# Attention scores of a fused cross-attention and mixture-of-experts block: one fp32 product each, or two float32r products over stacked high and low parts

## The chip, the cores and the metric

The kernel runs on the 8 cores of one Trainium2 chip. Each core takes 4 of the 32 batches and all of the weights; the cores exchange nothing. The metric is the device time of the slowest core in microseconds, the median over runs of the whole program. A core has a TensorE (PE in the rows), a VectorE (DVE), a ScalarE (ACT), a GpSimd (POOL) and a SyncE (SP), which here only issues DMAs.

## The reference

For each batch, x is 256 tokens by 256 features and the context is 77 keys by 128 features. Sixteen heads of 16 features attend over the context; then comes a feed-forward part with a shared branch of 256 hidden features and 8 experts of 128, of which the router picks two a token.

```python
q = (layernorm(x) @ Wq + bq); k = ctx @ Wk + bk; v = ctx @ Wv + bv     # 16 heads of 16
attn = softmax(q_h @ k_h.T / 4)                                        # per head: 256 x 77
x = x + tanh(g_xattn) * (concat(attn @ v_h) @ Wo + bo)
h = layernorm(x)
shared = (silu(h @ shared_gate) * (h @ shared_up)) @ shared_down
coef = top-2 of softmax(h @ router), all other experts 0
routed = sum over e: coef_e * ((silu(h @ gate_e) * (h @ up_e)) @ down_e)
x = x + tanh(g_ffn) * (routed + shared)
```

All is float32.

## The kernel before

Each engine runs one list of steps, written out by hand at the end of its block, and meets the others through semaphores. A step is named after what it does and numbered by batch b (0 to 3), then by part. No engine leaves its order: a step that waits holds back all steps behind it on that engine.

**Attention of a batch.** `norm_stats` and `norm` on DVE, with `inv_std1` on POOL between them, give the normalised rows xh. `turn_x` on PE transposes them, `x_out` on DVE copies them out, `queries` on PE makes the projection into bank ps_a, and `queries_out` on ACT writes qT with the bias. Keys are made once for all batches: `turn_ctx`, `ctx_out`, `keys` on PE, `keys_out` on DVE (bias and scale), and per batch `keys_spread` on POOL, which writes kbd: the keys of 8 heads laid out block by block along 616 columns, each head's rows masked to its own block. kbd has two buffers, one for even and one for odd batches. A score step `scores(b, s)` is one fp32 product of 128 queries with 308 columns of kbd, 4 heads; eight steps make a batch. A fp32 product shows as two records of matmul in the trace. Each is followed by `maxima(b, s)` on DVE and `exps(b, s)` on ACT (four exponentials of 77 columns), and two banks of ps_s alternate, so scores(b, s) waits for exps(b, s-2).

The probabilities are turned by PE (`turn_p(b, t, c)`), copied by ACT and DVE (`probs_out`), and multiplied with the spread values vbd in `attend(b, t)`, twice per batch. vbd is filled once by twelve DMAs that SyncE issues when both `values_out` steps of ACT have run. `normalise`, `turn_o`, `attended_out`, `out_proj` and `residual` finish the batch's attention.

**Feed-forward of a batch.** `norm2_stats` (DVE), `inv_std2` (POOL), `norm2` (DVE), `turn_x2` (PE), `x2_hi` (ACT) and `x2_lo` (DVE) give x2T as a high float32r part and a low one. The ten chunks of `gate_up(b, m)` make 12 products of 256 columns each, three for each of two rows of weights and two of weights' kinds: high by high, high by low, low by high. `gate_tanh`, `gate`, `hidden`, `weighted`, `hidden_hi` and `hidden_lo` bring a chunk to its two parts, and `down(b, m)` makes its six products. `route`, `top2`, `coefs` and `turn_coefs` find the two experts.

**Weights' parts.** The feed-forward weights come in six pieces of 128x1280 (numbers 0 to 5: gate, gate, up, up, down, down), the sixth into the first's room once that is free. ACT rounds each to float32r (`weights_hi(n)`), and the rest is made by `weights_lo(n)`: piece 0 on DVE, pieces 1 to 5 on POOL. `gate_up(0, 0)` waits for the low parts of the four gate and up pieces, and the first `gate_tanh` for all six.

```python
DVE_PIECES = (0,)
...
def weights_lo(n):                       # on DVE; the same on POOL
    dve.wait_ge(w_fhi, n + 1)
    V.tensor_tensor(ffn_pieces[n][2], ffn_whole[:, n % N_WHOLE], f32(ffn_pieces[n][1]), ALU.subtract
                    ).then_inc(w_flo_dve, 1)
```

Lines that the rows name: L302 `queries`, L310 `keys`, L330 `scores`, L349 `turn_p`, L362 `attend`, L371 `turn_o`, L381 `out_proj`, L393 `turn_x2`, L428 `gate_up`, L450 `down`, L502 `queries_out`, L705 `norm2`, L758 `gate` on DVE, L777 `weights_lo` on DVE, L855 `biased` (adds the gained bias to x, POOL), L868 `keys_spread`, L884 `weighted`, L889 `hidden_lo`, L894 `weights_lo` on POOL, L216 the vbd copies.

## Time and profile before

| what | value |
|---|---|
| median of 3 runs | 185.81 us (185.75 to 186.93) |
| the profiled execution's own time | 186.1 us |
| span of its core 0 (the timelines and windows are of this core) | 183.5 us |
| spans of all cores | 180.8 to 183.5 us |
| PE busy | 165.0 us (90% of the page's span, 183.3 us) |
| DVE, ACT, POOL busy | 95.4, 87.4, 100.3 us |

The span runs from the first to the last instruction of a core; 2.6 us of the execution lie around it. Busy time is an average over two very different stretches, so it is to be read by stage. "Granted clock" is TensorE's clock as a share of its full speed.

### The profile page before, as it was taken

The page shows a single profiled execution, that of the slowest core. Times are in us where ns is not written, and L with a number is a line of the kernel's source. Part 1 is how long each engine was busy: PE and PEld are TensorE (multiplying, and loading weights), DVE is VectorE, ACT ScalarE, POOL GpSimd, SP SyncE. Part 2 cuts the span into 40 slices and gives each one's busy share as a digit, 9 for nine tenths or more (in the row PEclk, how much of TensorE's full clock was granted, in tenths as well). Part 3 has the DMA queues.
Part 4 walks back from the last instruction along what each step waited for, and adds up shares of the span by engine and source line. Part 5 has one row for each costly group of instructions (what it writes and reads, how often), then busy time and mean ns, then how long its engine had stood idle before and what let it go on. Part 6 is the DMA issues. An engine that isn't in the chain of part 4 may idle for free.

```text
span 183.3 us, 3524 instructions; the slowest of 8 cores (180.8 to 183.5 us)
## 1 busy us (share of the span) xinstructions
PE 165.0 (90%) x1196; PEld 151.8 (83%) x1196; DVE 95.4 (52%) x290; ACT 87.4 (48%) x270; POOL 100.3 (55%) x119
## 2 busy tenths in 40 slices
PE   0399949888599999999999999999999999999982
PEld 0366738757499998998999999999999999999982
DVE  0363855945456634167754545577542745453511
ACT  2115988855163437537176545385333353424240
...
PEclk9999999999789999999999999999999999999999
...
GB/s 112 216 304 341 147 37 250 14 0 0 0 4 2 216 13 4 2 0 2 5 2 213 20 57 0 4 0 2 205 87 2 0 4 0 132 156 3 0 0 57
DMA packets 5755, 11.96 MB, mean 65 GB/s; under 512 B 688, under 2 KB 4203, under 8 KB 5227
## 3 DMA queue, kind: packets, MB, share of 16 engines
...
## 4 chain that ended last, share of the span: by engine, by line
PE 70%; POOL 7%; DVE 2%; issue 1%; ACT 0%; ACTq 0%
PE ps_gu L428 31%; PE ps_d L450 14%; PE ps_c L362 6%; PE ps_s L330 6%; PE ps_c L381 3%; POOL wd L894 3%; PE ps_b L349 2%; PE ps_a L302 2%; POOL wu L894 2%; PE ps_a L393 1%; PE ps_c L349 1%; POOL h L889 1%; DVE xh L635 1%; PE ps_a L409 1%; PE ps_a L407 1%
## 5 line engine op out<-in xcount | busy, mean ns | idle before, releaser
L889 POOL TENSOR_TENSOR h<-ffn_whole,h 128x256 fp32r<-128x256 f32 x40 | 29.2, 741 | 37.1 <-ACT h L565 37.1
L428 PE MATMUL ps_gu<-x2T,wg 128*128 128x256 f32 x240 | 37.0, 290 | 0.0
L450 PE MATMUL ps_d<-wd,h 128*128 128x256 f32 x240 | 34.9, 288 | 0.5 <-POOL h L889 0.4
L428 PE MATMUL ps_gu<-x2T,wu 128*128 128x256 f32 x240 | 35.1, 282 | 0.0
L512 ACT ACTIVATE pr<-ps_s,mx 128x77 f32<-128x77 f32 x128 | 30.1, 343 | 6.6 <-DVE mx L655 6.6
L450 PEld LDWEIGHTS ps_d<-wd,h 128*128 128x128 f32 x240 | 30.5, 188 | 1.9 <-ACT h L565 0.8
L428 PEld LDWEIGHTS ps_gu<-x2T,wg 128*128 128x128 f32 x240 | 31.5, 189 | 0.4
L428 PEld LDWEIGHTS ps_gu<-x2T,wu 128*128 128x128 f32 x240 | 31.4, 189 | 0.0
L884 POOL TENSOR_TENSOR ffn_whole<-ffn_whole 128x256 f32<-128x256 f32 x32 | 23.5, 744 | 13.7 <-DVE ffn_whole L766 9.7
L758 DVE SCALAR_TENSOR_TENSOR ffn_whole<-ffn_whole,ps_gu 128x256 f32<-128x256 f32 x31 | 13.0, 419 | 27.6 <-ACT ffn_whole L550 27.4
L550 ACT ACTIVATE ffn_whole<-ps_gu 128x256 f32<-128x256 f32 x31 | 11.9, 384 | 25.6 <-PE ps_gu L428 25.6
L330 PE MATMUL ps_s<-kbd,qT 128*128 128x308 f32 x64 | 21.8, 444 | 1.9 <-ACT pr L512 1.9
L565 ACT CAST h<-ffn_whole 128x256 fp32r<-128x256 f32 x40 | 15.9, 413 | 15.5 <-POOL ffn_whole L884 9.4
L362 PEld LDWEIGHTS ps_c<-vbd,pT 128*128 128x128 f32 (+1 forms) x160 | 19.5, 188 | 2.5 <-DVE pT L665 2.1
L362 PE MATMUL ps_c<-vbd,pT 128*128 128x136 f32 (+1 forms) x160 | 20.1, 279 | 1.4 <-DVE pT L665 1.4
L766 DVE TENSOR_TENSOR ffn_whole<-ps_gu,ffn_whole 128x256 f32<-128x256 f32 x40 | 16.8, 421 | 8.7 <-POOL h L889 4.3
L655 DVE TENSOR_REDUCE mx<-ps_s 128x4 f32<-128x308 f32 x32 | 14.6, 471 | 7.3 <-PE ps_s L330 7.0
L868 POOL TENSOR_TENSOR kbd<-kt,consts 128x616 f32<-128x616 f32 x8 | 10.9, 1377 | 9.4 <-PE ps_s L330 5.6
L330 PEld LDWEIGHTS ps_s<-kbd,qT 128*128 128x128 f32 x64 | 11.0, 199 | 4.4 <-ACT pr L512 2.1
L876 POOL TENSOR_TENSOR ffn_whole<-ffn_whole 128x256 f32<-128x256 f32 x9 | 6.6, 732 | 10.6 <-ACT ffn_whole L555 10.5
L349 PE MATMUL ps_b<-consts,pr 128*128 128x128 f32 (+1 forms) x48 | 8.3, 284 | 0.9 <-ACT pr L512 0.9
L381 PE MATMUL ps_c<-wo,oT 128*128 128x256 f32 x32 | 7.7, 382 | 0.7 <-ACT oT L527 0.7
...
## 6 DMA issues: line engine op xcount, KB each, us to landing
...
```

What stands on the lines that cost most here:

```text
L330: mm(ps_s[:, s % 2, 0:HALF], qT[:, m, t * P:(t + 1) * P], kbd[:, b % 2, m, h * HALF:(h + 1) * HALF], start=True, stop=True).then_inc(a_s, 1)
L349: last = nc.tensor.transpose(p_bank(c)[0:rows, n * P:(n + 1) * P], pr[:, t, m, i * P:i * P + rows], ident)
L362: last = mm(ps_c[:, m * VW:(m + 1) * VW], pT[0:rows, t, at], vbd[0:rows, i, :, m, b], start=(i == 0), stop=(i == NB - 1))
L381: last = mm(ps_c[:, t * D:(t + 1) * D], oT[:, m, t * P:(t + 1) * P], wo[:, m], start=(m == 0), stop=(m == KD - 1))
L428: last = mm(ps_gu[:, n_ch % 2, at:at + S], w2[:, w, k, m * P:(m + 1) * P], x2T[:, b % 2, a, k], start=(n == 0), stop=(n == 3 * KD - 1))
L450: last = mm(ps_d[:, t * D:(t + 1) * D], h2[:, n_ch % HBUF, a, t * P:(t + 1) * P], wd[:, w, m], start=(m == 0 and n == 0 and t == 0), stop= ...
L512: last = nc.scalar.activation(pr[:, t, m, at:at + LK], ps_s[:, s % 2, j * LK:(j + 1) * LK], ACT.Exp, bias=mx[:, s, j:j + 1])
L565: nc.scalar.copy(h2[:, n_ch % HBUF, 0], hf[:, n_ch % HBUF]).then_inc(f_hhi, 1)
L655: V.tensor_reduce(mx[:, s], ps_s[:, s % 2, 0:HALF].rearrange("p (j k) -> p j k", j=HPS), AX.X, ALU.max, negate=True).then_inc(a_mx, 1)
L766: V.tensor_tensor(hf[:, n_ch % HBUF], ps_gu[:, c, S:2 * S], sg[:, c], ALU.mult).then_inc(f_h, 1)
L884: G.tensor_tensor(v, v, coef_rows[:, b % 2, m - NSH], ALU.mult).then_inc(f_hc, 1)
L889: G.tensor_tensor(h2[:, n_ch % HBUF, 1], hf[:, n_ch % HBUF], f32(h2[:, n_ch % HBUF, 0]), ALU.subtract).then_inc(f_hlo, 1)
```

## The change

The scores go from fp32 to float32r, in a form that keeps the low parts. Queries are split into a high part (`queries_hi`, ACT) and the rest (`queries_lo`, DVE), and stacked over the 128 rows: 64 rows hold the high part of four heads, 64 the low part of the same four. Keys are split likewise (`keys_hi`, ACT; `keys_lo`, DVE), from a projection whose weights are laid out so that each group of four heads appears twice over the rows; it takes four products in place of two, and wk's load doubles to 256 KB. `keys_spread(b, g)` writes, for a group g of four heads, the high parts in both halves and the low parts in both halves, with the scale in the mask. A score step is then two float32r products of 308 columns with the same queries: first with the spread high keys, then with the low ones. kbd has one buffer, and from batch 1 on keys_spread(b, g) waits for the last score of the batch before with that group. The step s of a batch is now t = s // 4, g = s % 4.

The low part of weight pieces 0 and 2, the first and the third, is made on DVE, each in four steps of 320 columns, `weights_lo(n, c)`; POOL keeps 1, 3, 4 and 5. All four engines have new orders. The diff shows the functions and the beginning of each order, and PE's end; the line "..." marks what is left out. `maxima`, `exps` and `attend` compute what they did. At POOL's end, `hidden_lo(3, 6)` now comes ahead of `weighted(3, 8)`.

```diff
--- before.py
+++ after.py
...
 HALF = GW // 2
+QG = HEADS // 4
+HG = HEADS // QG
...
-        qT = sb("qT", [P, KD, S])
-        kt = sb("kt", [P, B, KD, LK])
-        kbd = sb("kbd", [P, 2, KD, GW])
+        qs = sb("qs", [P, QG, S], F32R)
+        kt = sb("kt", [P, B, 2, QG, LK])
+        kbd = sb("kbd", [P, 2, QG, HALF], F32R)
...
-        DVE_PIECES = (0,)
+        DVE_PIECES = (0, 2)
+        LO_STEPS = 4
...
-                    sp.wait_ge(w_flo_dve, 1)
+                    sp.wait_ge(w_flo_dve, LO_STEPS)
...
 
                 pe.wait_ge(w_bvr, 1)
                 pe.wait_ge(l_wo, 16)
+                pe.wait_ge(a_klo, 3)
                 for m in range(KD):
                     last = mm(ps_gu[:, 0, 0:D], bv_rows[:, m], wo[:, m], start=(m == 0), stop=(m == KD - 1))
                 last.then_inc(w_bvwo, 1)
...
                         last = mm(ps_a[:, m * S:(m + 1) * S], wq[:, k, m * P:(m + 1) * P], xT[:, k],
                                   start=(k == 0), stop=(k == KD - 1))
-                    last.then_inc(a_q, 1)
+                last.then_inc(a_q, 1)
 
             def keys():
+
                 pe.wait_ge(a_cT, 1)
                 pe.wait_ge(l_wk, 16)
-                for m in range(KD):
-                    mm(ps_s[:, m, 0:B * LK], wk[:, m * P:(m + 1) * P], cT[:].rearrange("p b k -> p (b k)"),
+                for g in range(QG):
+                    mm((ps_gu if g // 2 else ps_s)[:, g % 2, 0:B * LK], wk[:, g], cT[:].rearrange("p b k -> p (b k)"),
                        start=True, stop=True).then_inc(a_k, 1)
 
             def values(h):
...
                 last.then_inc(a_v, 1)
 
             def scores(b, s):
-                t, m, h = s // (2 * KD), s // 2 % KD, s % 2
-                if s in (0, 2):
-                    pe.wait_ge(a_qT, KD * b + m + 1)
-                    pe.wait_ge(a_kbd, KD * b + m + 1)
+                t, g = s // QG, s % QG
+                if t == 0:
+                    pe.wait_ge(a_qlo, 2 * b + g % 2 + 1)
+                    pe.wait_ge(a_kbd, QG * b + g + 1)
                 if b > 0 or s > 1:
                     pe.wait_ge(a_exp, NSTEP * b + s - 1)
-                mm(ps_s[:, s % 2, 0:HALF], qT[:, m, t * P:(t + 1) * P], kbd[:, b % 2, m, h * HALF:(h + 1) * HALF],
-                   start=True, stop=True).then_inc(a_s, 1)
+                for n in range(2):
+                    last = mm(ps_s[:, s % 2, 0:HALF], qs[:, g, t * P:(t + 1) * P], kbd[:, n, g], start=(n == 0), stop=(n == 1))
+                last.then_inc(a_s, 1)
 
             def turn_p(b, t, c):
 
...
                 nc.scalar.copy(vn[:, :, :, 2 * h:2 * h + 2, 0:DK].rearrange("k j m b d -> k (j m) b d"),
                                bank[0:LK].rearrange("k (b n d) -> k n b d", b=2, d=DK)).then_inc(a_vn, 1)
 
-            def queries_out(b, m):
-                act.wait_ge(a_q, KD * (b + 1))
+            def keys_hi(g):
+                act.wait_ge(a_k, g + 1)
+                act.wait_ge(l_small, 16)
+                nc.scalar.activation(kt[:, :, 0, g].bitcast(F32R),
+                                     (ps_gu if g // 2 else ps_s)[:, g % 2, 0:B * LK].rearrange("p (b k) -> p b k", b=B),
+                                     ACT.Identity, bias=bk[:, g:g + 1]).then_inc(a_khi, 1)
+
+            def queries_hi(b, h):
+
+                act.wait_ge(a_q, b + 1)
                 if b == 0:
                     act.wait_ge(l_small, 16)
                 else:
                     act.wait_ge(a_s, NSTEP * b)
-                nc.scalar.activation(qT[:, m], ps_a[:, m * S:(m + 1) * S], ACT.Identity, bias=bq[:, m:m + 1]
-                                     ).then_inc(a_qT, 1)
+                own = slice(h * ROWS, (h + 1) * ROWS)
+                for m in range(KD):
+                    last = nc.scalar.activation(qs[own, 2 * m + h], ps_a[own, m * S:(m + 1) * S], ACT.Identity,
+                                                bias=bq[own, m:m + 1])
+                last.then_inc(a_qhi, 1)
 
             def exps(b, s):
                 t, m, h = s // (2 * KD), s // 2 % KD, s % 2
...
             def x_out(b):
                 dve.wait_ge(a_xTp, b + 1)
                 if b > 0:
-                    dve.wait_ge(a_q, KD * b)
+                    dve.wait_ge(a_q, b)
                 V.tensor_copy(xT[:].rearrange("p a b -> p (a b)"), ps_a[:]).then_inc(a_xT, 1)
 
-            def keys_out(m):
-                dve.wait_ge(a_k, m + 1)
-                dve.wait_ge(l_small, 16)
-                V.tensor_scalar(kt[:, :, m], ps_s[:, m, 0:B * LK].rearrange("p (b k) -> p b k", b=B),
-                                bk[:, m:m + 1], SCALE, ALU.add, ALU.mult).then_inc(a_kt, 1)
+            def keys_lo(g):
+                dve.wait_ge(a_khi, g + 1)
+                V.scalar_tensor_tensor(kt[:, :, 1, g],
+                                       (ps_gu if g // 2 else ps_s)[:, g % 2, 0:B * LK].rearrange("p (b k) -> p b k", b=B),
+                                       bk[:, g:g + 1], kt[:, :, 0, g], ALU.add, ALU.subtract).then_inc(a_klo, 1)
+
+            def queries_lo(b, h):
+
+                dve.wait_ge(a_qhi, 2 * b + h + 1)
+                own, other = (slice(n * ROWS, (n + 1) * ROWS) for n in (h, 1 - h))
+                for m in range(KD):
+                    last = V.scalar_tensor_tensor(qs[other, 2 * m + h], ps_a[own, m * S:(m + 1) * S], bq[own, m:m + 1],
+                                                  f32(qs[own, 2 * m + h]), ALU.add, ALU.subtract)
+                last.then_inc(a_qlo, 1)
 
             def maxima(b, s):
                 dve.wait_ge(a_s, NSTEP * b + s + 1)
...
                 rows = x1[:, b].rearrange("p a b -> p (a b)")
                 V.scalar_tensor_tensor(rows, ps_d[:], gains[:, 2:3], rows, ALU.mult, ALU.add).then_inc(f_acc, 1)
 
-            def weights_lo(n):
+            def weights_lo(n, c):
                 dve.wait_ge(w_fhi, n + 1)
-                V.tensor_tensor(ffn_pieces[n][2], ffn_whole[:, n % N_WHOLE], f32(ffn_pieces[n][1]), ALU.subtract
-                                ).then_inc(w_flo_dve, 1)
+                own = slice(c * FW // LO_STEPS, (c + 1) * FW // LO_STEPS)
+                V.tensor_tensor(ffn_pieces[n][2][:, own], ffn_whole[:, n % N_WHOLE, own], f32(ffn_pieces[n][1][:, own]),
+                                ALU.subtract).then_inc(w_flo_dve, 1)
 
             def invariants():
                 V.memset(eps[:], EPS).then_inc(w_zero, 1)
...
-            def keys_spread(b, m):
+            def keys_spread(b, g):
 
                 if b == 0:
-                    pool.wait_ge(a_kt, m + 1)
+                    pool.wait_ge(a_klo, g + 1)
                     pool.wait_ge(l_consts, 16)
-                elif b > 1:
-                    pool.wait_ge(a_s, NSTEP * (b - 1))
-                G.tensor_tensor(kbd[:, b % 2, m].rearrange("p (j k) -> p j k", j=HPM),
-                                kt[:, b, m].unsqueeze(1).broadcast_to([P, HPM, LK]),
-                                key_mask.unsqueeze(2).broadcast_to([P, HPM, LK]), ALU.mult).then_inc(a_kbd, 1)
+                else:
+                    pool.wait_ge(a_s, NSTEP * (b - 1) + QG + g + 1)
+                G.tensor_tensor(kbd[:, :, g].rearrange("p n (j k) -> p n j k", j=HG),
+                                kt[:, b, :, g].unsqueeze(2).broadcast_to([P, 2, HG, LK]),
+                                key_mask.unsqueeze(1).unsqueeze(3).broadcast_to([P, 2, HG, LK]), ALU.mult
+                                ).then_inc(a_kbd, 1)
 
...
+            turn_ctx(); keys(); turn_x(0); values(0); queries(0); bias_through_wo(); values(1); scores(0, 0)
+            scores(0, 1); scores(0, 2); scores(0, 3); turn_x(1); turn_p(0, 0, 0); scores(0, 4); queries(1)
+            scores(0, 5); turn_p(0, 0, 1); turn_p(0, 0, 2); scores(0, 6); scores(0, 7); turn_p(0, 1, 0)
+            attend(0, 0); scores(1, 0); scores(1, 1); turn_p(0, 1, 1); turn_p(0, 1, 2); scores(1, 2); attend(0, 1)
+            scores(1, 3); scores(1, 4); turn_o(0); out_proj(0); scores(1, 5); scores(1, 6); turn_p(1, 0, 0)
+            turn_p(1, 0, 1); turn_p(1, 0, 2); scores(1, 7); attend(1, 0); turn_x2(0); turn_p(1, 1, 0)
+            turn_p(1, 1, 1); turn_p(1, 1, 2); gate_up(0, 0); route(0); gate_up(0, 1); attend(1, 1); turn_coefs(0)
...
+            gate_up(3, 2); down(2, 9); gate_up(3, 3); down(3, 0); gate_up(3, 4); gate_up(3, 5); down(3, 1)
+            down(3, 2); gate_up(3, 6); gate_up(3, 7); down(3, 3); gate_up(3, 8); gate_up(3, 9); down(3, 4)
+            down(3, 5); down(3, 6); down(3, 7); down(3, 8); down(3, 9)
...
+            ctx_out(); gains_tanh(); keys_hi(0); keys_hi(1); keys_hi(2); keys_hi(3); values_out(0); wr_hi()
+            queries_hi(0, 0); queries_hi(0, 1); weights_hi(0); values_out(1); exps(0, 0); weights_hi(1)
+            exps(0, 1); exps(0, 2); weights_hi(2); probs_out(0, 0); exps(0, 3); exps(0, 4); weights_hi(3)
+            exps(0, 5); exps(0, 6); queries_hi(1, 0); exps(0, 7); probs_out(0, 1); queries_hi(1, 1); weights_hi(4)
+            exps(1, 0); exps(1, 1); weights_hi(5); exps(1, 2); attended_out(0); exps(1, 3); exps(1, 4)
+            probs_out(1, 0); exps(1, 5); exps(1, 6); exps(1, 7); x2_hi(0); probs_out(1, 1); gate_tanh(0, 0)
+            route_exp(0); gate_tanh(0, 1); hidden_hi(0, 0); hidden_hi(0, 1); coefs_out(0); gate_tanh(0, 2)
...
+            ones(); invariants(); norm_stats(0); norm(0); bv_spread(); gain_half(); keys_lo(0); keys_lo(1)
+            keys_lo(2); x_out(0); keys_lo(3); norm_stats(1); wr_lo(); queries_lo(0, 0); queries_lo(0, 1)
+            maxima(0, 0); bias_gained(); maxima(0, 1); maxima(0, 2); norm(1); weights_lo(0, 0); weights_lo(0, 1)
+            maxima(0, 3); x_out(1); maxima(0, 4); weights_lo(0, 2); weights_lo(0, 3); maxima(0, 5)
+            probs_out(0, 0, 1); maxima(0, 6); probs_out(0, 0, 2); maxima(0, 7); weights_lo(2, 0); queries_lo(1, 0)
+            norm_stats(2); queries_lo(1, 1); normalise(0, 0); maxima(1, 0); maxima(1, 1); probs_out(0, 1, 1)
+            probs_out(0, 1, 2); maxima(1, 2); weights_lo(2, 1); weights_lo(2, 2); weights_lo(2, 3)
+            normalise(0, 1); maxima(1, 3); maxima(1, 4); residual(0); maxima(1, 5); norm2_stats(0)
+            probs_out(1, 0, 1); probs_out(1, 0, 2); maxima(1, 6); maxima(1, 7); norm2(0); normalise(1, 0)
+            x2_lo(0); probs_out(1, 1, 1); probs_out(1, 1, 2); norm(2); norm_stats(3); gate(0, 0); top2(0)
...
+            values_zero(); inv_std1(0); keys_spread(0, 0); keys_spread(0, 1); inv_std1(1); keys_spread(0, 2)
+            keys_spread(0, 3); biased(0); biased(1); keys_spread(1, 0); keys_spread(1, 1); keys_spread(1, 2)
+            keys_spread(1, 3); weights_lo(1); weights_lo(3); weights_lo(4); weights_lo(5); keys_spread(2, 0)
+            keys_spread(2, 1); inv_std2(0); keys_spread(2, 2); keys_spread(2, 3); inv_std1(2); biased(2)
+            inv_std1(3); hidden_lo(0, 0); hidden_lo(0, 1); biased(3); gate(0, 3); weighted(0, 2); weighted(0, 3)
...
+    consts = np.concatenate([np.eye(P), SCALE * (row % ROWS // DK == np.arange(HG)), np.tile(np.arange(E), (P, 1))],
...
+    wk = np.tile(np.asarray(L0_xattn_Wk).reshape(DC, QG, 1, ROWS), (1, 1, 2, 1)).reshape(DC, QG * P)
```


## Rows read from the trace of the kernel before

**Rows 1.** The page's 40 slices: PE's busy tenths, and its granted clock in tenths.

```profile
PE   0399949888599999999999999999999999999982
...
PEclk9999999999789999999999999999999999999999
```

**Rows 2.** Windows of 10 us: busy time and count for each engine, then granted clock, DMA.

```profile
30.00:40.00 10.00, 8.43 (x54) 6.75 (x53) 7.08 (x21) 8.33 (x23) 9.29 (x8) 1.00 0.19 69
40.00:50.00 10.00, 7.40 (x44) 5.97 (x43) 5.01 (x15) 3.22 (x11) 7.11 (x5) 0.91 0.00 0
50.00:60.00 10.00, 10.00 (x80) 9.50 (x78) 6.24 (x28) 4.60 (x17) 3.90 (x4) 0.92 0.01 2
```

**Rows 3.** The chain of waits, in order of time: start, length, engine, tile, line.

```profile
43.37 2.89 POOL wd L894
...
49.09 2.05 PE ps_s L330 x4
51.14 0.69 PE ps_b L349 x4
...
52.62 2.95 PE ps_gu L428 x24
55.56 0.44 PE ps_c L349 x4
56.00 1.42 PE ps_gu L428 x12
...
66.97 0.22 PE ps_b L349 x2
67.19 1.04 PE ps_s L330 x4
```

**Rows 4.** Groups by line and shape: busy, mean ns, idle before and its releaser.

```profile
L758 DVE SCALAR_TENSOR_TENSOR ffn_whole<-ffn_whole,ps_gu 128x256 f32<-128x256 f32 x31 | 13.0, 419 | 27.5 <-ACT ffn_whole L550 27.4
...
L868 POOL TENSOR_TENSOR kbd<-kt,consts 128x616 f32<-128x616 f32 x8 | 10.9, 1380 | 9.6 <-PE ps_s L330 5.7 <-DVE kt L648 4.0
...
L894 POOL TENSOR_TENSOR wu<-ffn_whole,wu 128x1280 fp32r<-128x1280 f32 x2 | 5.8, 2898 | 0.0
...
L502 ACT ACTIVATE qT<-ps_a,small 128x256 f32<-128x256 f32 x8 | 3.6, 474 | 4.6 <-PE ps_a L302 4.1 <-PE ps_s L330 0.5
```

**Rows 5.** Timeline of PE, start and tail: start, length, line, operation, count.

```profile
8.30 2.42 PE L310 MATMUL ps_s<-cT,wk 128*128 128x308 f32 x4 [0.87 <-ACT cT L488]
...
28.48 2.49 PE L362 MATMUL ps_c<-vbd,pT 128*128 128x136 f32 x20
...
37.19 0.66 PE L371 MATMUL ps_b<-consts,on 128*128 128x128 f32 x4
38.52 1.99 PE L381 MATMUL ps_c<-wo,oT 128*128 128x256 f32 x8 [0.68 <-ACT oT L527]
...
174.04 3.99 PE L450 MATMUL ps_d<-wd,h 128*128 128x256 f32 x30
178.47 1.65 PE L450 MATMUL ps_d<-wd,h 128*128 128x256 f32 x12 [0.43 <-POOL h L889]
```

**Rows 6.** Timeline at 19 to 25 and at 116.5 us, DVE and POOL rows.

```profile
19.28 2.51 POOL L855 TENSOR_TENSOR x<-x,bo_gained 128x512 f32<-128x512 f32 x2 [3.80 <-DVE bo_gained L800]
...
20.69 2.44 DVE L777 TENSOR_TENSOR wg<-ffn_whole,wg 128x1280 fp32r<-128x1280 f32 x1
...
21.73 2.49 POOL L868 TENSOR_TENSOR kbd<-kt,consts 128x616 f32<-128x616 f32 x1
...
116.60 1.48 POOL L884 TENSOR_TENSOR ffn_whole<-ffn_whole 128x256 f32<-128x256 f32 x2
116.67 1.56 DVE L705 TENSOR_SCALAR x2h<-x,mv,rstd 128x256 f32<-128x256 f32 x2 [1.14 <-POOL rstd L843]
```

**Rows 7.** Timeline of SyncE's queue: the twelve vbd copies.

```profile
16.93 9.46 SPq L216 DMA_DIRECT2D vbd<-vn  x12
```

**Rows 8.** Timeline of PE on core 1, turn_x2(0).

```profile
46.85 0.66 PE L393 MATMUL ps_a<-consts,x2h 128*128 128x128 f32 x4 [2.08 <-DVE x2h L705]
```

187 lines of the change are left out of this document (79 added, 108 removed).

## The prediction

> **What bounds the kernel now.** I read the page's slices first. TensorE (PE) is busy in nine tenths or more of every slice from the eleventh on and ragged in the first ten, and the granted clock dips once, in the slice at 50 us [rows 1]. The windows say the same in numbers: PE is busy 7.4 to 8.4 us of each 10 up to 50 us, then 10.00 of 10 [rows 2]. So there are two regimes. From 52.62 us, the first gate_up, to the tail PE runs without a gap, and every microsecond taken off PE there comes off the time. Before that, attention of batches 0 and 1 is a chain over four engines. The chain of waits shows which link is last: the low parts of weight pieces on GpSimd (POOL), 2.89 us each [rows 3], then the reciprocal deviation that norm2(0) needs and that stands behind them in POOL's queue, then turn_x2(0) on PE. ScalarE (ACT) and VectorE (DVE) are half busy, so added work costs only where it stands in that chain.
>
> **Part 1, scores.** The chain gives four fp32 score records, two scores, 1.04 us: 0.52 a score. A float32r product of 256 columns costs 1.42/12 = 0.118 us [rows 3]. A changed score is two float32r products of 308 columns. Bounds: 0.118 each if the weight load sets the pace, and 0.118 x 308/256 = 0.142 if the columns do. I take 0.14, since columns were the larger load at 256 already, and get 0.28 a score, 0.24 less. The Trainium skill (TensorE: Matmul & The Clock Gate, Back-to-back issue gap) puts a lone product at its columns over 2.4 GHz plus about 2.5 ns; by that 308 columns are an estimated 131 ns, and 16 scores would save 0.3 us more. Sixteen scores (batches 2 and 3) lie in the dense stretch after the first gate_up: 16 x 0.24 = 3.8 us off. The four-group keys add two cold fp32 products ahead of turn_x(0) and 128 KB to wk's load; both are in the start, below.
>
> **Part 2, what is moved across the first gate_up.** Four transposes and the two of the small block (0.44 + 0.22 = 0.66 us) of turn_p(1,1) now come before it; the router's eight products (0.8 us, between turn_p's end at 51.83 and 52.62) come behind it [rows 3]. Net +0.2 us in the dense stretch. All scores of batch 1 stay ahead of it. The tail: PE now stands 0.43 us still for hidden_lo and a little more inside the 3.99 us for 30 products that need 3.55 [rows 5]. In the changed orders hidden_lo(3,6) stands ahead of weighted(3,8) on POOL and one more down ahead of the last gate_up, so most of that goes: -0.7 us, at best -0.9, at worst 0.
>
> **Part 3, the added work that is hidden.** keys_spread now runs sixteen times on 128x616 in place of eight, at 1.22 us undisturbed (mean 1.38) [rows 4]: +10 us on POOL, less 2.9 for the piece it loses. POOL stands at 7.1 of 10 us in the window at 40 and 3.9 in that at 50 [rows 2]. queries_hi is four ACTs a batch instead of two (0.47 each, 0.36 apart) [rows 4] and queries_lo four DVE operations at 0.42, taken from the nearest row of a DVE operation with one PSUM input. In batches 2 and 3 PE has gate_ups in between that cover them; uncovered, they cost 0.7 + 1.5 us a batch.
>
> **Part 4, the start, followed forward.** I went through the changed orders with the durations of the rows. The two extra cold key products (about 1.0 us each, two took 2.42 with their drain [rows 5]) are half repaid, since ctx_out no longer stands behind the load of small: the first queries are ready 0.6 us later. The two halves of queries_hi and queries_lo and bias_gained then put the first exps at 19.2 us, 1.8 later. ACT does weights_hi(0) ahead of values_out(1), which ends at 19.3 instead of 16.9. That wait matters: SyncE's twelve vbd copies hang on it and take 9.46 us to issue [rows 7], and behind them are x[2], x[3] and the sixth weight piece. They end at 28.8, and attend(0,0), at 28.48 before [rows 5], starts at 30.6; between 29.5 and 30.9 by how long they take to land. DVE reaches maxima(1,2) at 36.2 and is free at about 36.7.
>
> **Part 5, the step that decides.** There DVE has weights_lo(2,1), (2,2), (2,3), and only behind them normalise(0,1), for which turn_o(0), out_proj(0), residual(0), norm2(0) and turn_x2(0) wait in turn. POOL has weights_lo(1), (3), (4), (5) in one row from 31 us, each 2.9 us [rows 4], up to 43. All seven are operations with two SBUF inputs. What happens when such operations meet is in the trace. weights_lo(0) on DVE began at 20.69 under POOL's two `biased`, which ended at 21.79, and took 2.44 us, 1.34 beyond that end. POOL's keys_spread, begun at 21.73, took 2.49 instead of 1.22 [rows 6]. They took turns, whole instruction by whole instruction. At 116.6 two x2h operations met two POOL operations queued back to back: together they took 1.56 us, 0.8 each where one alone shows 0.4, while POOL's took 1.48 [rows 6]. So each DVE operation waited for one POOL operation, and the second did not ride along with the first. The Trainium skill (SBUF — State Buffer, SBUF: two separate sides) says that the port pair which the two engines share is locked for the whole instruction and "the other fully blocks"; by that rule, the trace agrees, a short step behind a long one costs the long one.
>
> Applied: the first step waits for POOL's weights_lo(3) or (4) to end (36.8), runs 0.4; POOL takes 2.85; the second step ends at 40.4, the third at 43.7. Without turns normalise(0,1) would start at 38.8, when attend(0,1) is done. It starts at 43.7: 5 us late, 6 if the first step just misses an end. From its end, 44.4, the durations before hold: turn_o 0.66 and out_proj 1.99 [rows 5] with the ACT copy between, residual, statistics, POOL (now free), the late exps(1,3) to (1,7) that ACT holds behind attended_out(0), and attend(1,0) 2.3. Turn_x2(0) lands at 53.6, gate_up(0,0) at 55.7. PE has by then stood still for 5 us. Before, it stood still 2.1 us at 46 and the next stretch ran at half clock (2.05 us for four score records, 1.04 later) [rows 3]. On core 1 the same turn_x2 took 0.66 us at full clock [rows 8] and the core ended 2.7 us sooner. So I add 1.1 us for turn_o and out_proj at half clock, which is 0 at least and 2.0 at most. gate_up(0,0): 56.8 us, against 52.62.
>
> **The sum.** Span: 183.5 + (56.8 - 52.6) + 0.2 - 3.8 - 0.7 = 183.4 us. The profiled execution took 186.1, so 2.6 lie around the span (median of the runs 185.8): 186.0 us. With its own bounds (clock 0 to 2.0, attend -1.1 to +0.3, one missed end +1.2, scores and tail 0.5) 183.5 to 188.
>
> **Rivals.**
> (a) DVE's steps are not held up: they slip in before POOL's row starts, or run through as one. normalise(0,1) starts at 38.8, turn_x2(0) comes at 48.1 straight behind attend(1,0), no cold stretch, gate_up(0,0) at 50.0. Span 183.5 - 2.6 + 0.2 - 3.8 - 0.7 = 176.6, time 179.2. For it: 320 columns are only 0.4 us. Against: [rows 6].
> (b) The three steps ride along behind one wait: normalise(0,1) at about 41, 2.3 us late, gate_up(0,0) at 52.5 and no full cold stretch. Time 181.7. For it: DVE starts its next instruction before the last is recorded as ended. Against: the two x2h at 0.8 each.
> (c) Slower: kbd has one buffer now, so keys_spread(3,g) waits for scores(2,4+g), and the hidden_lo and weighted products that PE's downs need stand behind it on POOL, between 70 and 110 us. Four of them at 1.2 us with nothing covering them would be a gap of up to 4.8 us; I price it at 2.8, so 188.8. It decides once POOL's idle time ahead of a down is under 1.2 us. Against: POOL is busy half of that stretch.
> (d) The float32r products of 308 columns run no faster than fp32: no 3.8 us, 189.8. Against: the 256-column row at a quarter of the price per column.
>
> **How the numbers follow.** The forecast has 0.54, (a) 0.16, (b) 0.18, (c) 0.10, (d) 0.02. A measurement of this kernel tells no change from about 1% (184.0 to 187.7). Of the forecast's 0.54, 0.08 falls under 184.0, 0.36 within, 0.10 above. Faster: 0.08 + 0.16 + 0.16 of (b) = 0.40; same: 0.36 + 0.02 = 0.38; slower: 0.10 + 0.12 = 0.22. The two signs both hold much, so the likeliest case's own range, 183.5 to 188, stands beside the full one, which reaches to (a)'s middle and short of (c): 179.0 to 188.4.
>
> **What the changed profile would show.** Score records of 308 columns about 0.14 us apart. On DVE the last three of the 128x320 low-part operations at up to 3 us each, not 0.4, and normalise(0,1) near 44. If they show 0.4, (a) holds. PE idle some 5 us ahead of turn_o(0), the clock low just behind it, and the first gate_up near 57. PE without a gap between there and the tail; gaps at 70 to 110 us with a POOL release would be (c). I am wrong most easily in part 5: the walk sets DVE's and POOL's queues side by side to within 1 us, and everything hangs on their meeting.

## The result, and the profile after

The changed kernel is slower: 190.97 us (190.17 to 191.39) against 186.37 us for the kernel before on the same chip, ratio 1.024 with a 95% interval of 1.018 to 1.030, so by 2 to 3%. In two later comparisons it was 1.029 (1.023 to 1.035) and 1.023 (1.019 to 1.027). The prediction was 186.0 us, range 179.0 to 188.4; the measured time lies above it. The profiled execution took 191.17 us. Its slowest core is core 1 with a span of 189.0 us; core 0 has 187.3. Which core is slowest changes: it was core 1, 3, 5 and 0 in the four executions. On one chip, that of the first group of experiments, cores 0 to 3 ran at a lower granted clock in every execution of the kernel before (0.96 to 0.97, against 0.99 to 1.00 on cores 4 to 7), which lengthens its times.

First the page's slices of the changed kernel, which answer to [rows 1]:

```profile
PE   0399398681888999999999999999999999999992
...
PEclk9999759969699999999999999999999999999999
```

Where the granted clock dipped in one stretch of two slices before, it dips in three stretches now, and PE's unbroken stretch begins two slices later. The windows of core 1 (busy time and count of PE, weight load, DVE, ACT, POOL; then clock) answer to [rows 2]:

```profile
30.00:40.00 10.00, 7.10 (x45) 5.91 (x44) 8.89 (x22) 8.53 (x27) 10.00 (x6) 0.91 0.37 125
40.00:50.00 10.00, 5.41 (x28) 4.71 (x28) 7.97 (x7) 3.18 (x14) 6.26 (x3) 0.84 0.00 0
50.00:60.00 10.00, 8.83 (x55) 7.16 (x54) 6.94 (x17) 4.68 (x17) 5.42 (x7) 0.91 0.00 0
```

PE is busy 5.4 of the 10 us from 40 to 50, 2.0 less than in [rows 2] (core 0 before, core 1 now), while DVE goes from 5.0 to 8.0. The chain of waits (start, length, engine, tile, line) answers to [rows 3] and says who holds whom:

```profile
39.79 3.09 DVE wu L804 x2
42.89 2.22 issue
45.10 1.50 DVE wu L804
...
56.00 2.02 DVE x2h L731 x2
```

In [rows 3] a POOL row stood at 43 us, the weight pieces themselves. Now DVE's own low-part steps do (L804), with 2.22 us of "issue" between them: time in which DVE waited for nothing that a semaphore shows. The timeline of core 1 tells what it waited for. These are POOL's and DVE's rows (answering to [rows 4, 6]):

```profile
32.86 3.16 POOL L925 TENSOR_TENSOR wg<-ffn_whole,wg 128x1280 fp32r<-128x1280 f32 x1
35.96 2.91 POOL L925 TENSOR_TENSOR wu<-ffn_whole,wu 128x1280 fp32r<-128x1280 f32 x1
38.82 6.01 POOL L925 TENSOR_TENSOR wd<-ffn_whole,wd 128x1280 fp32r<-128x1280 f32 x2
44.80 1.47 POOL L898 TENSOR_TENSOR kbd<-kt,consts 128x616 fp32r<-128x616 f32 x1
...
31.79 1.45 DVE L804 TENSOR_TENSOR wu<-ffn_whole,wu 128x320 fp32r<-128x320 f32 x1
33.28 0.87 DVE L673 SCALAR_TENSOR_TENSOR qs<-ps_a,small,qs 64x256 fp32r<-64x256 f32 x2
39.71 6.90 DVE L804 TENSOR_TENSOR wu<-ffn_whole,wu 128x320 fp32r<-128x320 f32 x3
```

Three operations of 320 columns took 6.90 us. POOL's pieces kept their 2.9 to 3.2 us each, so nearly all of the waiting fell to the short ones. The last step ends at 46.6, 1.8 us past the end of POOL's last piece at 44.8: keys_spread, from 44.80 to 46.27, had its turn in between. The two `queries_lo` operations at 33.28, with one input in PSUM, took 0.44 us each beside a running POOL piece: they were not held up. The PE rows of the same core, answering to [rows 5]:

```profile
31.73 2.49 PE L369 MATMUL ps_c<-vbd,pT 128*128 128x136 f32 x20
...
39.07 3.74 PE L369 MATMUL ps_c<-vbd,pT 128*128 128x136 f32 x20
...
47.29 0.66 PE L378 MATMUL ps_b<-consts,on 128*128 128x128 f32 x4 [3.92 <-DVE on L703]
48.62 3.58 PE L388 MATMUL ps_c<-wo,oT 128*128 128x256 f32 x8 [0.68 <-ACT oT L544]
...
58.06 0.66 PE L400 MATMUL ps_a<-consts,x2h 128*128 128x128 f32 x4 [0.19 <-DVE x2h L731]
...
60.21 0.96 PE L435 MATMUL ps_gu<-x2T,wg 128*128 128x256 f32 x6
...
180.19 3.28 PE L457 MATMUL ps_d<-wd,h 128*128 128x256 f32 x24
183.90 1.67 PE L457 MATMUL ps_d<-wd,h 128*128 128x256 f32 x12 [0.43 <-POOL h L920]
```

PE stands still 3.92 us for normalise(0,1), and out_proj(0) behind that takes 3.58 us for the 1.99 of [rows 5]: half clock. The groups by line, answering to [rows 4], count what the change added:

```profile
L337 PE MATMUL ps_s<-kbd,qs 128*128 128x308 f32 x64 | 16.3, 358 | 5.9 <-ACT pr L529 4.0 <-DVE qs L673 1.8
...
L898 POOL TENSOR_TENSOR kbd<-kt,consts 128x616 fp32r<-128x616 f32 x16 | 19.6, 1238 | 14.7 <-PE ps_s L337 10.1
```

### The profile page after: what moved, and what is told of

Its sections match the earlier page's. It is cut to its first block, busy times and chain, and to the rows that moved or that the text cites. A ratio compares the mean times of both kernels' runs of the same rounds, so it can differ in the third digit from the quotient of the medians.

```text
span 189.0 us, 3588 instructions; the slowest of 8 cores (186.5 to 189.0 us)
## 1 busy us (share of the span) xinstructions
PE 165.5 (88%) x1200; PEld 155.0 (82%) x1200; DVE 110.8 (59%) x315; ACT 93.6 (50%) x282; POOL 106.8 (57%) x126
## 4 chain that ended last, share of the span: by engine, by line
PE 72%; DVE 12%; ACT 5%; issue 4%; DMA 3%; POOL 2%; SPq 0%; ACTq 0%; DVEq 0%; POOLq 0%
PE ps_gu L435 27%; PE ps_d L457 14%; PE ps_c L369 6%; PE ps_c L388 5%; PE ps_a L307 4%; PE ps_s L337 3%; DVE wu L804 3%; DMA cin<-in_ctx 3%; DVE qs L673 3%; PE ps_b L356 2%; ACT pr L529 2%; PE ps_a L290 1%; DVE mx L681 1%; PE ps_s L316 1%; ACT wg L592 1%
## 5 line engine op out<-in xcount | busy, mean ns | idle before, releaser
L457 PE MATMUL ps_d<-wd,h 128*128 128x256 f32 x240 | 33.2, 285 | 0.5 <-POOL h L920 0.4
L898 POOL TENSOR_TENSOR kbd<-kt,consts 128x616 fp32r<-128x616 f32 x16 | 19.6, 1238 | 14.7 <-PE ps_s L337 10.1
L337 PE MATMUL ps_s<-kbd,qs 128*128 128x308 f32 x64 | 16.3, 358 | 5.9 <-ACT pr L529 4.0
L369 PE MATMUL ps_c<-vbd,pT 128*128 128x136 f32 (+1 forms) x160 | 21.3, 290 | 0.0
L369 PEld LDWEIGHTS ps_c<-vbd,pT 128*128 128x128 f32 (+1 forms) x160 | 20.6, 200 | 0.2 <-DVE pT L691 0.2
L337 PEld LDWEIGHTS ps_s<-kbd,qs 128*128 128x128 f32 x64 | 10.7, 206 | 8.6 <-issue 3.8
L885 POOL TENSOR_TENSOR x<-x,bo_gained 128x512 f32<-128x512 f32 x4 | 5.7, 1422 | 9.3 <-DVE xh L652 7.7
L388 PE MATMUL ps_c<-wo,oT 128*128 128x256 f32 x32 | 9.2, 441 | 0.7 <-ACT oT L544 0.7
## 6 DMA issues: line engine op xcount, KB each, us to landing
ffn_whole<-in_wu SPq DMA_DIRECT2D x2, 640.0 KB, 11.9
```

Of the source, the lines that this page charges most:

```text
L337: last = mm(ps_s[:, s % 2, 0:HALF], qs[:, g, t * P:(t + 1) * P], kbd[:, n, g], start=(n == 0), stop=(n == 1))
L369: last = mm(ps_c[:, m * VW:(m + 1) * VW], pT[0:rows, t, at], vbd[0:rows, i, :, m, b], start=(i == 0), stop=(i == NB - 1))
L388: last = mm(ps_c[:, t * D:(t + 1) * D], oT[:, m, t * P:(t + 1) * P], wo[:, m], start=(m == 0), stop=(m == KD - 1))
L457: last = mm(ps_d[:, t * D:(t + 1) * D], h2[:, n_ch % HBUF, a, t * P:(t + 1) * P], wd[:, w, m], start=(m == 0 and n == 0 and t == 0), stop= ...
L898: G.tensor_tensor(kbd[:, :, g].rearrange("p n (j k) -> p n j k", j=HG), kt[:, b, :, g].unsqueeze(2).broadcast_to([P, 2, HG, LK]), key_mask ...
```

## The experiments

Four groups, each on one chip beside the kernel before (188.92, 185.8, 186.05 and 186.2 us). The four kernels of the first group are read by the spans of cores 4 to 7, whose mean is 182.1 us for the kernel before, and two of them were run again. "Changed" below is the changed kernel. No kernel leaves part of the computation out; some add products that nobody reads.

### The changed kernel again

> The changed kernel unaltered, beside the three below, so that each is compared on the same chip. First measured at 1.024 of the kernel before; the same is expected here, 1.02 to 1.03, with the three DVE steps of the third piece taking 6.9 us together and the first gate_up of core 0 near 58.5 us. If the first gate_up comes at another time while those steps still take 6.9 us, the half-clock stretches at the start vary by chip and not the turns.

> The changed kernel unaltered, for the comparison with the three beside it on one chip: 1.02 to 1.03 of the kernel before.

Measured: 191.06 us, 1.029 (1.023 to 1.035); and 190.86 us, 1.023 (1.019 to 1.027). The three steps took 6.88 and 6.90 us on core 0, the first gate_up came at 58.78 and 58.49. On all 24 cores of the three profiled executions the steps took 6.82 to 6.92 us, though they began anywhere between 36.8 and 39.8 us.

### One step in place of three

```diff
-  weights_lo(2, 1); weights_lo(2, 2); weights_lo(2, 3); normalise(0, 1)
+  weights_lo(2, 1, 4); normalise(0, 1)        # one operation, 960 columns
```

> The changed kernel with the last three low-part steps of the third piece on VectorE joined into one of 960 columns, at the same place. Theory (turns): VectorE and GpSimd take the shared way to SBUF by whole instructions in turn, so three steps wait for three GpSimd operations and one waits for one. The joined step takes at most 2.9 + 1.0 us instead of 6.9, turn_o(0) starts 3 to 4.5 us sooner, and the time falls from 191.0 to between 186 and 188. Rival (the columns, or VectorE's load): the same 960 columns cost the same 6.9 us, and the time stays within 1 us of 191. Rival (the clock): PE still stands 4 to 5 us ahead of turn_o and out_proj(0) runs at half clock.

> The changed kernel with steps (2,1) to (2,3) as one operation of 960 columns. Theory of turns: one hold-up instead of three, 3.0 us instead of 6.9, and no stop of TensorE ahead of turn_o(0), so neither the half clock behind it: 3.9 and 2.0 us, less what normalise(0,1) then waits for attend(0,1) (1 us), so 4.5 to 5 us, 0.975 of the changed kernel and within 1% of the kernel before. Rival, that the work itself and not its division costs: 0.99 of the changed kernel at most.

First run: 187.67 us against 188.92; on cores 4 to 7 a mean span of 181.9 us against 182.1. Second: 185.66 us, 0.998 of before (0.995 to 1.001) and 5.2 us less than changed beside it. DVE and PE of core 0 in the second:

```profile
38.02 3.03 DVE L804 TENSOR_TENSOR wu<-ffn_whole,wu 128x960 fp32r<-128x960 f32 x1
...
41.74 0.66 PE L378 MATMUL ps_b<-consts,on 128*128 128x128 f32 x4 [0.44 <-DVE on L703]
43.07 1.99 PE L388 MATMUL ps_c<-wo,oT 128*128 128x256 f32 x8 [0.68 <-ACT oT L544]
```

The same work in one operation takes 3.03 us instead of 6.90 (3.02 to 3.04 on all cores). PE's wait falls to 0.44 and out_proj is back at full clock. The whole loss of the change hangs on the division into three.

### The third piece back on POOL

```diff
-  DVE_PIECES = (0, 2)
+  DVE_PIECES = (0,)              # and weights_lo(2) between (1) and (3) on POOL
```

> The changed kernel with the third piece's low part given back to GpSimd as one operation, between its second and fourth; the scores and all other orders stay. Theory (turns): normalise(0,1) starts as soon as attend(0,1) is done, some 4 us sooner; GpSimd's row is 2.9 us longer and ends at about 47 us, which inv_std2(0) then waits for. First gate_up at about 55 us on core 0 (58.5 now), time 187 to 188.5. Rival (the split scores are what costs): the time stays at 190 or more.

187.03 us against 188.92, but on cores 4 to 7 a mean span of 182.7 us against 182.1. This is the whole change except the third piece (the first one's four steps stay): the loss is gone, and no gain over the kernel before is shown. Its x2h operations met keys_spread(2,2) and (2,3), as in the changed kernel, and turn_x2(0) waited 1.04 us for them:

```profile
48.68 2.44 POOL L898 TENSOR_TENSOR kbd<-kt,consts 128x616 fp32r<-128x616 f32 x2
...
48.75 2.53 DVE L731 TENSOR_SCALAR x2h<-x,mv,rstd 128x256 f32<-128x256 f32 x2 [0.33 <-POOL rstd L873]
```

### The low parts in steps, old scores

```diff
-  DVE_PIECES = (0,)
+  DVE_PIECES = (0, 2); LO_STEPS = 4     # in the kernel before
-  maxima(0, 2); weights_lo(0);
+  maxima(0, 2); weights_lo(0, 0) ... weights_lo(0, 3);     # four in a row
+  weights_lo(2, 0) behind maxima(0, 7), (2, 1) to (2, 3) ahead of normalise(0, 1)
```

> The kernel before, with only the low parts changed: first and third piece on VectorE in four steps each, the last three steps of the third directly ahead of normalise(0,1); fp32 scores and the old orders. Theory (turns): the three steps meet GpSimd's row of weight pieces there too and take 5 to 8 us, of which the 2.9 us that GpSimd no longer works and its wait of 4 us ahead of inv_std2(0) give some back; time 187 to 190, slower than 186.4. Rival (the steps are cheap, the slow-down comes from the scores part or the new orders): 184 to 187.

> The kernel before with its old scores and orders, and only the low parts of the first and third weight pieces on VectorE in four steps each. On the other chip 1.03 of the kernel before. If that holds here, the low parts alone cost more than the whole change, 5.6 us against 5, and the new scores give back 1 to 2; if it is 1.02 or less, the two parts of the change cost nearly nothing but together.

194.51 us against 188.92, on cores 4 to 7 a mean span of 188.5 against 182.1; again 192.61 us, 1.032 (1.029 to 1.035), so more than the whole change and above the 187 to 190 that I had expected. I had put the cost at the third piece. POOL, DVE and PE rows of core 0 in the second run show a larger one at the first piece:

```profile
19.65 2.50 POOL L857 TENSOR_TENSOR x<-x,bo_gained 128x512 f32<-128x512 f32 x2 [3.71 <-DVE bo_gained L802]
22.11 1.48 POOL L870 TENSOR_TENSOR kbd<-kt,consts 128x616 f32<-128x616 f32 x1
23.55 3.12 POOL L896 TENSOR_TENSOR wg<-ffn_whole,wg 128x1280 fp32r<-128x1280 f32 x1
...
21.07 6.35 DVE L779 TENSOR_TENSOR wg<-ffn_whole,wg 128x320 fp32r<-128x320 f32 x4
...
28.86 1.40 PE L331 MATMUL ps_s<-kbd,qT 128*128 128x308 f32 x2 [5.53 <-ACT pr L513]
```

The first piece, 2.44 us as one operation [rows 6], takes 6.35 as four. The steps end behind `biased`, keys_spread and a weight piece in turn, and PE stands still 5.53 us. The third piece adds a stop of 2.83 us at 46. The changed kernel spreads the first piece's steps between maxima(0,2) and (0,5), so this run prices steps in a row against a full POOL queue, and not the change's own first piece.

### Half clock behind the stop

```diff
+  def keep_busy(n): n times mm(ps_d[:, 0:P], ident, ident)      # 128 columns, nobody reads it
-  scores(1, 4); turn_o(0)
+  scores(1, 4); keep_busy(28); turn_o(0)       # 14 in the second kernel
```

> The changed kernel with 28 products of 128 columns, whose results nobody reads, on PE ahead of turn_o(0), in the stretch where PE stands still. Theory (the clock takes a part of the loss): out_proj(0) runs at full clock, 2.0 us instead of 3.6 to 3.8, the router and scores behind it too, and the time falls by 1.5 to 2.5 us. Rival (the clock behind the gap is hidden by the chain over the other engines, or does not come from the gap): less than 0.5 us.

> The changed kernel with 14 unused products of 128 columns on TensorE (written to a bank that nobody reads then) behind scores(1,4), where it stands still for 4.2 us before turn_o(0). By the rows of the run with 28 of them they take 3.0 us warm and about 4 with a cold start, so they end before normalise(0,1) does. Theory, that out_proj(0) and the scores behind it are slow because TensorE stood still: out_proj takes 1.99 us instead of 3.78 and the four score records 0.9 instead of 1.6, the first gate_up of core 0 comes at 56.4 instead of 58.8, ratio to the changed kernel 0.988. Rival, that something behind out_proj bounds the start anyway (exps(1,3) on, GpSimd's keys_spread): under 0.5 us, ratio 0.998.

With 28: 192.47 us against 188.92, on cores 4 to 7 a mean span of 187.9, as the changed kernel has elsewhere (187.6 to 188.0). The products took 6.42 us and ran 2.1 us past normalise(0,1), so what the clock gave they took. With 14: 189.03 us, 1.018 (1.012 to 1.024). The changed kernel was not in this group; against its 1.023 to 1.029 in the others that is 1.0 to 2.0 us less, and the mean span of all cores is 186.2 against 187.8 to 188.0. Core 0:

```profile
41.26 3.29 PE L375 MATMUL ps_d<-consts 128*128 128x128 f32 x28
45.73 0.66 PE L382 MATMUL ps_b<-consts,on 128*128 128x128 f32 x4 [1.19 <-DVE on L707]
47.07 2.00 PE L392 MATMUL ps_c<-wo,oT 128*128 128x256 f32 x8 [0.67 <-ACT oT L548]
```

out_proj takes 2.00 instead of 3.78 and the four score records 0.92 instead of 1.59, while normalise(0,1) comes no sooner. The first gate_up came at 57.22, not at the 56.4 expected. From the normalised product of normalise(0,1) to the first gate_up it is 11.8 to 12.2 us on the eight cores, where the changed kernel has 13.2 to 14.2 on 24: means 11.9 and 13.7. Half clock behind the stop costs 1.8 us there, not the 1.1 I had priced.

### All waits filled

```diff
+  keep_busy(4) ahead of scores(0, 2), (0, 3) and (1, 1), keep_busy(2) ahead of scores(1, 2)
+  scores(1, 4); keep_busy(14); turn_o(0)       # on the changed kernel
```

> The changed kernel with unused products in all of TensorE's waits that the runs have found cold behind them: four ahead of scores(0,2), (0,3) and (1,1), two ahead of scores(1,2), fourteen ahead of turn_o(0). It prices all half-clock stretches of the start together. Theory, by the two kernels filled in one place each (2.0 us at turn_o(0), 1.9 us in the four short waits): most of both, 3.3 us together, 0.983 of the changed kernel, and the three steps still take 6.9 us. Rival, that the steps' meeting with GpSimd's row swallows what comes earlier, since the row does not start sooner: 2.0 us, 0.989, no better than the fourteen alone.

188.49 us, 1.012 (1.008 to 1.015), 2.4 us less than changed beside it (0.988 by the medians): nearer to the rival's 2.0 than to 3.3. On core 0 the steps still took 6.68 us and normalise(0,1) came only 1.2 us sooner. The wait left behind the 14 products was longer and half clock came back, as on cores 2, 3 and 4 and not on 1, 5, 6 and 7:

```profile
43.92 0.66 PE L382 MATMUL ps_b<-consts,on 128*128 128x128 f32 x4 [1.67 <-DVE on L707]
45.25 3.56 PE L392 MATMUL ps_c<-wo,oT 128*128 128x256 f32 x8 [0.68 <-ACT oT L548]
```

Core 1 of this execution shows the same three steps without POOL. There POOL's fourth piece stood still for its high part from ACT, just as the steps began:

```profile
37.60 2.90 POOL L929 TENSOR_TENSOR wd<-ffn_whole,wd 128x1280 fp32r<-128x1280 f32 x1
41.18 3.24 POOL L929 TENSOR_TENSOR wd<-ffn_whole,wd 128x1280 fp32r<-128x1280 f32 x1 [0.68 <-ACT wd L596]
...
40.19 1.47 DVE L808 TENSOR_TENSOR wu<-ffn_whole,wu 128x320 fp32r<-128x320 f32 x3
```

The steps took 1.47 us together, against 6.22 to 6.68 on the other seven cores of the same execution. The division alone costs nothing: the waiting is there only where a POOL operation is.

### Norm2 and POOL's order

```diff
-  keys_spread(2, 1); inv_std2(0); keys_spread(2, 2); keys_spread(2, 3); inv_std1(2)
+  keys_spread(2, 1); inv_std2(0); inv_std1(2); keys_spread(2, 2); keys_spread(2, 3)
```

> The changed kernel, but keys_spread(2,2) and (2,3) stand behind inv_std1(2) on GpSimd, so that no long GpSimd operation is queued when norm2(0) begins. Theory of turns: the two x2h operations, 2.1 us in the changed kernel, take 0.73 again, the first gate_up comes 1.3 us sooner, ratio to the changed kernel 0.993 (1.3 of 191). Rival, that x2h was slow for another reason (its data, its columns, the clock of the hour): still 2.1 us, ratio 1.000.

191.09 us against 191.06: no difference. The keys_spread operations only moved from 53.70 to 54.31, so they still met x2h (54.59, 2.31 us). So the run does not tell the two theories apart. It does show that the turns cost little at this place, since attend(1,0) holds PE until 56.5 us on core 0: turn_x2(0) waited 0.48 us here, and not at all beside a 1.67 us x2h in the changed kernel of this group.

```diff
-  keys_spread(2, 0); keys_spread(2, 1); inv_std2(0); keys_spread(2, 2); keys_spread(2, 3); inv_std1(2)
+  inv_std2(0); inv_std1(2); keys_spread(2, 0) ... keys_spread(2, 3)    # third piece on POOL too
```

> The third piece's low part whole on GpSimd (as in the second kernel of the first group of experiments), and inv_std2(0) and inv_std1(2) ahead of all four keys_spread(2,g). Theory: the reciprocal deviation is then ready as soon as the statistics are, near 47.7 us on core 0 instead of 48.7, and x2h takes 0.73 in place of 2.53, ready 2.7 us sooner; but TensorE is in attend(1,0) until 50.3, so the first gate_up gains only 1.0: 52.5 on core 0 and 0.995 of that earlier kernel, so 0.985 of the kernel before. Rival, that GpSimd's row is what bounds the start and attend(1,0) follows: the whole 2.7 us, 0.976.

> The kernel with the third piece's low part on GpSimd and the deviations ahead of keys_spread(2,g), unaltered, for the comparison with the two above on one chip. Last time 0.994 of the kernel before; the same is expected, 0.985 to 0.997, first gate_up of core 0 at 53.0.

184.57 us, 0.994 of before (0.990 to 0.998), 6.5 us under changed beside it; again 185.16 us, 0.997 (0.994 to 1.000). Less than the 0.985 first expected, which started from the first group's times. DVE and PE of core 0 in the first of the two:

```profile
49.10 0.73 DVE L731 TENSOR_SCALAR x2h<-x,mv,rstd 128x256 f32<-128x256 f32 x2
...
48.46 2.59 PE L369 MATMUL ps_c<-vbd,pT 128*128 128x136 f32 x20
50.89 0.60 PE L400 MATMUL ps_a<-consts,x2h 128*128 128x128 f32 x4
```

x2h started 0.4 us ahead of POOL's keys_spread and took 0.73, not 2.53, and turn_x2(0) followed attend(1,0) without a wait, as expected. Three more orders on top of it:

```diff
-  attend(1, 0); turn_x2(0)        # PE
+  turn_x2(0); attend(1, 0)
-  norm2(0); normalise(1, 0); x2_lo(0)      # DVE
+  norm2(0); x2_lo(0); normalise(1, 0)
-  weights_hi(0); values_out(1)    # ACT
+  values_out(1); weights_hi(0)
```

> The kernel just above with three more orders: turn_x2(0) ahead of attend(1,0) on TensorE, x2_lo(0) ahead of normalise(1,0) on VectorE, values_out(1) ahead of weights_hi(0) on ScalarE. Theory: turn_x2(0) comes at 48.6 us, its two copies are hidden by attend(1,0), and the first gate_up follows turn_p(1,1) near 51.6 on core 0, 0.9 sooner than above: 0.980 of the kernel before. values_out(1) ends 1.3 us sooner, which is worth nothing if attend(0,0) waits for turn_p and not for the copies of vbd. Rival, that attend(1,0) put late makes normalise(1,0) and attend(1,1) late in turn: a gap behind gate_up(0,1), no gain over the kernel above.

187.97 us, 1.013 (1.006 to 1.020): 1.018 of the kernel without these orders, where 0.980 of the kernel before was expected. PE of core 0:

```profile
50.73 0.66 PE L400 MATMUL ps_a<-consts,x2h 128*128 128x128 f32 x4 [1.41 <-DVE x2h L731]
51.22 4.15 PE L369 MATMUL ps_c<-vbd,pT 128*128 128x136 f32 x20
```

PE now waited 1.41 us for x2h with nothing to do, attend(1,0) ran at half clock (4.15 for 2.59), and normalise(1,0), the transposes behind it and gate_up came at 56.88, 3.9 us later than above; 0.85 us of that was there already at turn_o(0). On core 4 attend(1,0) happened to stay at full clock (2.49 us), and from turn_x2(0) to gate_up it was 4.5 us, not 6.15 as on the others: 1.7 us are the clock. Even there gate_up came 1.3 us later than above (51.70 against 50.40), and that is the order. Attend(1,0) had been both the cover of the wait and what kept the clock up. The three orders were changed together, so their shares are not shown.

### Short waits filled, and scores twice

```diff
+  keep_busy(4) ahead of scores(0, 2), (0, 3) and (1, 1), keep_busy(2) ahead of scores(1, 2)
```

> The kernel with the third piece on GpSimd and the deviations first, and 14 unused products in four of TensorE's short waits between 19 and 36 us: four ahead of scores(0,2), (0,3) and (1,1), two ahead of scores(1,2). Theory: the short waits add up to the half clock at 20 to 27 and 37 to 41 us; filled, queries(1) takes 2.0 instead of 2.3 us and attend(0,1) 2.6 instead of 4.0, and the first gate_up of core 0 comes 1.4 to 1.8 us sooner, near 51.4: ratio to that kernel without the products 0.992. Rival: the products themselves run at half clock, 0.9 us of them in each wait of 1.3, overrun the waits and cost 1 to 2 us: 1.005 to 1.01.

183.22 us, 0.988 of before (0.984 to 0.992) and 1.9 us under the kernel without the products, at 185.16 beside it: the fastest of all, ahead of both kernels. The gain comes from the late cores. The first gate_up came between 50.28 and 54.25 us without the products and between 50.56 and 52.40 with them, and attend(0,1), 3.6 to 4.25 us on six of the eight cores without them, took 2.6 on all eight with them. Core 0, which I had put 1.4 to 1.8 us sooner, gained 0.17 (51.05 against 51.22). Two windows of it, first without and then with the products:

```profile
18.00:23.00 5.00, 1.81 (x7) 1.11 (x8) 4.16 (x11) 4.97 (x14) 2.64 (x3) 0.94 0.49 170
23.00:28.00 5.00, 5.00 (x25) 4.75 (x25) 3.42 (x7) 4.26 (x13) 2.54 (x3) 0.72 0.13 34
```

```profile
18.00:23.00 5.00, 3.76 (x27) 3.44 (x28) 4.08 (x11) 4.97 (x16) 2.64 (x3) 1.00 0.41 146
23.00:28.00 5.00, 4.00 (x25) 3.29 (x23) 4.64 (x9) 5.00 (x16) 3.75 (x4) 1.00 0.15 39
```

PE was busy 1.81 of 5 us, then "busy" for all 5 at a clock of 0.72; filled, the 25 records of the second window take 4.00 at full clock. The mean clock of the cores rises from 0.968 to 0.989 to 0.991 to 1.000.

```diff
-  for n in range(2):
+  for n in list(range(2)) * (2 if b > 1 else 1):
```

> The same kernel as the last but without the unused products, and each of the 16 scores of batches 2 and 3 computed twice into the same bank. It prices a changed score in place. By the profile's spacing of 0.14 us a record: 32 more records, 4.5 us, 1.024 of the kernel without them. If it costs clearly less than 4.5, TensorE was waiting in the dense stretch and the scores' saving of 3.8 us was partly covered; if more, the float32r score costs more than its own spacing.

188.11 us, 1.014 (1.009 to 1.018), 3.0 us over the kernel without. From the first gate_up of core 0 to the last downs: 176.32 - 52.75 = 123.57 us, against 171.20 - 51.22 = 119.98. So 3.59 us for 32 records. The windows of core 0, first scores once, then twice, show that some of it fell into waits:

```profile
60.00:80.00 20.00, 19.76 (x152) 19.10 (x150) 14.16 (x35) 12.99 (x43) 12.38 (x17) 1.00 0.16 54
80.00:100.00 20.00, 19.85 (x161) 19.35 (x160) 12.37 (x41) 11.79 (x41) 9.55 (x12) 1.00 0.19 68
```

```profile
60.00:80.00 20.00, 20.00 (x155) 19.58 (x154) 12.48 (x30) 11.86 (x40) 11.28 (x16) 1.00 0.17 54
80.00:100.00 20.00, 20.00 (x164) 19.75 (x163) 13.00 (x42) 10.08 (x32) 10.67 (x13) 1.00 0.20 68
```

With the 0.39 us of waits filled, 3.98 us, 0.124 a record. An added score costs 0.22 to 0.25 us, less than my 0.28. The Trainium skill's figure (TensorE: Matmul & The Clock Gate, Back-to-back issue gap), an estimated 131 ns for 308 columns, was nearer than my 0.14.

## Why the prediction was wrong, step by step

**Part 5, the mechanism: right.** DVE's short operations take turns with POOL's long ones, one for one. Three waits were predicted from 36.7 to 43.7 us; on core 0 they ran from 37.18 to 44.0. One step instead of three (3.03 us), the three steps where POOL stood still (1.47 us) and x2h ahead of or behind keys_spread (0.73 or 2.53) show that it is the meetings that cost, not the columns. Rivals (a) and (b) are out: the steps took 6.9 us, not 0.4 each, and not one wait. The Trainium skill (SBUF — State Buffer, SBUF: two separate sides) has the port pair locked for the whole instruction by whichever "starts first"; the trace agrees, with the added row that a DVE operation queued behind another does not ride along: each met another POOL operation, the last one keys_spread.

**The failed step: the time of the first gate_up, from parts 4 and 5.** It was put at 56.8 us and came at 58.52 on core 0 and 60.21 on core 1. Three terms are too small.

First, the clock in part 5: I priced one cold stretch at 1.1 us, 2.0 at most. Without it the walk from the normalised product to gate_up was right, 11.7 us against the 11.9 of the run with 14 products. With it 13.2 to 14.2 us were measured, so the stretch costs 1.8 in the mean. I had taken the price from four score records that were 1.04 us late [rows 3]. The trace of before had the rest in it, on core 0 with half clock and on core 1 without (start of turn_x2(0), then of gate_up):

```profile
48.01 1.07 PE L393 MATMUL ps_a<-consts,x2h 128*128 128x128 f32 x4 [2.08 <-DVE x2h L705]
52.47 0.96 PE L428 MATMUL ps_gu<-x2T,wg 128*128 128x256 f32 x6
...
49.83 0.96 PE L428 MATMUL ps_gu<-x2T,wg 128*128 128x256 f32 x6
```

From 48.01 to 52.47 are 4.46 us, from 46.85 [rows 8] to 49.83 are 2.98: 1.5 us for half clock over that stretch. There are also two more cold stretches that I did not foresee, on core 1 at 21 to 28 and 38 to 41 us.

Second, the way to the steps in parts 4 and 5. From the start of attend(0,0) they were put 6.1 us on, and came 7.8 (core 0) and 8.0 (core 1). weights_lo(2,0), 0.48 alone, took 1.22 and 1.45 us in its own turn with POOL, and queries_lo(1,0) and scores(1,1) wait behind it. What makes up the rest is open. That core 0 reached the steps only 0.5 late (37.18 for 36.7) is luck: attend(0,0) began 1.2 us sooner there than I had it (29.37 for 30.6). On core 1 it began 1.1 late (31.73), with queries(1) at half clock ahead of it (2.79 us, 1.98 before).

Third, which core: I followed core 0 alone and gave the range nothing for the others. On the eight cores the steps begin between 36.8 and 39.7 us, and core 1, the last, is 2.5 us behind core 0. It was 1.8 behind already at scores(0,1) (19.42 against 17.63).

**Parts 1 and 2, dense stretch: mis-sized.** The scores cost no more than predicted, but the stretch from the first gate_up to the last downs went from 121.57 us (core 0) to 119.99, 1.6 less and not 3.6. One more down stands inside it (0.71). PE has two small waits (0.24 between 60 and 80 us and 0.15 between 100 and 120 on core 0). And six products take 0.719 us from row to row where they took 0.7125, by 14 to 17 us of rows near the tail. Over the 120 groups of gate_ups and downs that would be 0.8, an estimate and an upper one, as the few rows before 140 us that can be compared do not show the difference clearly. What makes that spacing is open. With the 0.22 to 0.25 us of the doubled run in place of 0.28, 0.5 to 1.0 us more stay unexplained. The tail's -0.7 came to nothing: the wait for hidden_lo stands at 0.43 as in [rows 5], and the tail is shorter only by the down that moved out of it.

**Sum, on core 1.** 2.8 late at normalise(0,1), 0.6 from there to gate_up (13.7 us where the sum had 13.1), 2.2 in dense stretch and tail, less 0.4 around the span (2.2 instead of 2.6): the 5.2 us between 186.0 and 191.17. So the three turns, which the forecast had, are not what was missed.

**A reading.** PE is at nine tenths from the twelfth slice of [rows 1] on, not the eleventh, and the clock is below nine tenths in two slices. Nothing in the sum hangs on it.

**Part 3 and rival (c).** The hidden work stayed hidden: keys_spread x16 at 1238 ns, and PE was busy 57.61 of 58 us from 62 to 120 in the changed kernel (core 1). (c) is out, and (d) by the doubled scores, 0.22 to 0.25 us each and not 0.52. One cost was not foreseen, x2h in turns with keys_spread (2.10 us for 0.73); attend(1,0) covered all but 0.19 of it on core 1.

**What would have been gained.** The change without its third piece, and with the deviations first, is worth 0.3 to 0.6% (0.997 and 0.994). The three steps in a row take 5 to 6 us back.
